# A step's tokens transposed by a DMA instead of TensorE, and casts in memory cut into descriptors of 1024 elements

**Profile.** How to read it: one execution, slowest core, us unless ns; L and a number is a source line. 1 busy time by engine, 2 the same in 40 slices (tenths; PEclk the granted TensorE clock), 3 DMA queues, 4 the chain that set the end, 5 groups by cost and what they waited for, 6 DMA issues and landing times.

```text
span 1575.3 us, 19051 instructions; the slowest of 8 cores (1547.8 to 1575.3 us)
## 1 busy us (share of the span) xinstructions
PE 1189.2 (75%) x6405; PEld 552.9 (35%) x6405; DVE 643.4 (41%) x1252; ACT 519.8 (33%) x568; POOL 257.4 (16%) x286
## 2 busy tenths in 40 slices
PE   0477789697644998983984999998999899998000
PEld 0233233232211443431442555554455455554000
DVE  4138578687866736210110222221222122221588
ACT  1137978779843531110110111111111111111112
POOL 3000000000000010100021333332333233321431
PEclk9799999898865999995996999998999999999555
DMA  9999999999974777596776456389449711956894
GB/s 249 148 106 111 108 115 105 124 119 121 182 127 107 157 171 131 117 118 107 115 158 98 144 194 155 78 235 312 110 96 291 277 47 54 317 212 240 275 338 160
DMA packets 60365, 253.13 MB, mean 161 GB/s; under 512 B 25103, under 2 KB 25487, under 8 KB 53008
## 3 DMA queue, kind: packets, MB, share of 16 engines
q0 software_dynamic: 38288, 176.72, 62.2%
q1 hardware_dynamic: 19680, 71.00, 12.3%
q10 hardware_dynamic: 2304, 4.20, 0.7%
HBM read 554.30 MB, written 110.36 MB: 422 GB/s over the span
## 4 chain that ended last, share of the span: by engine, by line
PE 56%; DMA 16%; DVE 11%; ACT 6%; issue 5%; DVEq 4%; another core or an unknown queue 1%; POOL 0%; ACTq 0%; POOLq 0%; SPq 0%
PE po L750 11%; PE pg L720 10%; PE pu L726 10%; DMA wbuf<-wb,idxw 7%; ACT arg L825 4%; PE po L688 4%; PE psc L520 4%; DMA ysh_d<-yo 3%; PE pu L676 3%; PE pg L669 3%; PE pq L493 3%; DMA wrtb<-wrt 2%; DMA xm_d<-xm 2%; PE pq L504 2%; DVE arg L986 2%
## 5 line engine op out<-in xcount | busy, mean ns | idle before, releaser
L825 ACT ACTIVATE arg<-arg 128x2048 bf16<-128x2048 bf16 x128 | 237.5, 1900 | 44.9 <-DVE arg L986 44.7
L883 ACT ACTIVATE sg<-pg 128x512 bf16<-128x512 f32 x161 | 92.0, 572 | 417.4 <-PE pg L720 257.3
L720 PE MATMUL pg<-wbuf,xT 128*128 128x512 bf16 (+1 forms) x936 | 206.2, 363 | 24.0 <-DMA wbuf<-wb,idxw 22.9
L395 POOL DMA_INDIRECT wbuf<-wb,idxw x148 | 147.2, 994 | 433.5 <-PE pu L726 253.4
L750 PE MATMUL po<-wbuf,hT 128*128 128x512 bf16 x858 | 199.0, 389 | 17.8 <-DMA wbuf<-wb,idxw 17.8
L726 PE MATMUL pu<-wbuf,xT 128*128 128x512 bf16 (+1 forms) x936 | 205.2, 362 | 0.0
L520 PE MATMUL psc<-arg,vspb 128*16 128x512 bf16 x512 | 147.0, 417 | 75.1 <-ACT arg L825 74.6
L1402 DVE TENSOR_TENSOR hb<-sg,pu 128x512 bf16<-128x512 bf16 (+1 forms) x117 | 75.3, 643 | 314.0 <-PE pu L726 314.0
L890 ACT ACTIVATE yo<-po 128x512 f32<-128x512 f32 x110 | 65.4, 597 | 337.0 <-PE po L750 230.6
L986 DVE TENSOR_TENSOR arg<-pjw,qw 128x2048 bf16<-128x2048 bf16 x128 | 154.4, 1223 | 47.4 <-PE psc L520 44.0
L750 PEld LDWEIGHTS po<-wbuf,hT 128*128 128x128 bf16 x858 | 85.5, 100 | 125.3 <-issue 29.3
(11 more groups left out here) (186 smaller groups left out, 1047.4 us busy)
## 6 DMA issues: line engine op xcount, KB each, us to landing
wb<-wp POOLq DMA_DIRECT2D x12, 2048.0 KB, 166.8
eo_d<-yo SPq DMA_DIRECT2D x39, 512.0 KB
wb<-wp POOLq DMA_DIRECT2D x6, 2816.0 KB, 179.4
wbuf<-wp POOLq DMA_DIRECT2D x6, 2048.0 KB, 19.4
wb<-wp POOLq DMA_DIRECT2D x6, 1536.0 KB, 153.7
wbuf<-wp POOLq DMA_DIRECT2D x3, 2816.0 KB, 47.7
x<-x SPq DMA_DIRECT2D x4, 2048.0 KB, 23.0
x_d<-x SPq DMA_DIRECT2D x16, 512.0 KB, 31.9
```

What stands on the lines that cost most here:

```text
L395: e.indirect_dma_start(out=wbuf[b][:, PBASE[q]:PBASE[q] + PIECE[q]], out_offset=None, in_=d_wb[q][0:n * 128, :], in_offset=bass.IndirectOf ...
L720: r = e.matmul(pg[n % 2][:, 0:w], xT[j % 2][:, k * 128:(k + 1) * 128], wbuf[buf_of(j)][:, o:o + w], start=(k == 0), stop=(k == HC - 1))
L825: e.activation(arg[n % NARG][:], arg[n % NARG][:], AF.Tanh).then_inc(S["s_tanh"], 1)
```

**Timings so far.**

| what | before |
|---|---|
| time, median of 3 runs | 1564.33 us (1560.33 to 1716.29) |
| span of the profiled execution, slowest core | 1575.3 us |
| spans of the eight cores in it | 1547.8 to 1575.3 us |
| PE busy | 1189.2 us (75%) |
| DVE busy | 643.4 us (41%) |
| ACT busy | 519.8 us (33%) |
| POOL busy | 257.4 us (16%) |
| DMA packets | 60365, 253.13 MB |
| share of 16 engines' span: GpSimd's queue q0 | 62.2% |
| share of 16 engines' span: q1 | 12.3% |

**Computes.**

```python
# x: [2048, 1024] per core
def local_attention(x, w1, w2, v):           # K = 16 neighbours
    q, proj = x @ w1, pad(x) @ w2
    score = tanh(proj[:, idx] + q[:, None]) @ v
    return einsum('tk,tkh->th', softmax(score), pad(x)[idx])

def moe(x, w_router, wg, wu, wd, wg_s, wu_s, wd_s):   # E = 8, top 2, I = 1408
    cw = normalised_top2(softmax(x @ w_router.T))
    eo[e] = (silu(x @ wg[e]) * (x @ wu[e])) @ wd[e]
    return sum_e cw[:, e] * eo[e] + (silu(x @ wg_s) * (x @ wu_s)) @ wd_s

x = x + layernorm(local_attention(layernorm(x), ...))
x = x + layernorm(moe(layernorm(x), ...))
```

**Change tried.** SyncE issues a DMA transpose from `xs[j % 3]` to `xT[j % 2]` for each step. The first two are issued ahead of the stores of blocks 14 and 15 of the shared expert, and that of step j ahead of the store of block j-2 of the steps, once all gate and up products of step j-2 are done. The eight transposes of each step on TensorE, the copy on VectorE, and their semaphores are gone. `gather(s + 3)` waits for the transpose of step s to land. The casts in memory get `max_dma_last_dim=4096` (bytes of float32), so that a descriptor holds 1024 elements; the casts into SBUF (`cast_in`) have had 1024 elements in a row already.

```diff
@@ sync_program
+            def turn_x(j):
+                if j == 0:
+                    e.wait_ge(S["t_u"], 2 * IC)
+                    e.wait_ge(S["t_lg"], 1)
+                if j >= 2:
+                    e.wait_ge(S["t_u"], N0 + 3 * (j - 1))
+                e.wait_ge(S[f"ld_xs{j % 3}"], 16 * (j // 3 + 1))
+                e.dma_start_transpose(out=xT[j % 2].rearrange("p (c t) -> p c t", t=128),
+                                      in_=xs[j % 3][:]).then_inc(S[f"ld_xt{j % 2}"], 16)
+
             for m in range(M1):
+                if M0 - 2 <= m < M1 - 2:
+                    turn_x(m - M0 + 2)
                 e.wait_ge(S["s_y"], 2 * (m + 1))
@@ gpsimd_program: cast, and cast_last in the same way
                 e.dma_start(out=d_wb[q][rows, :].rearrange("p (c j) -> (p c) j", j=1024),
-                            in_=d_wp[q][rows, :].rearrange("p (c j) -> (p c) j", j=1024)).then_inc(
-                    S[sem], 16)
+                            in_=d_wp[q][rows, :].rearrange("p (c j) -> (p c) j", j=1024),
+                            max_dma_last_dim=4096).then_inc(S[sem], 16)
...
                 if s + 3 < NJ:
-                    e.wait_ge(S["t_xs"], s + 1)
+                    e.wait_ge(S[f"ld_xt{s % 2}"], 16 * (s // 2 + 1))
                     gather(s + 3)
@@ tensor_program
-            def x_transpose(j):
-                e.wait_ge(S[f"ld_xs{j % 3}"], 16 * (j // 3 + 1))
...
-                for c in range(HC):
-                    r = e.transpose(ptx[:, c * 128:(c + 1) * 128],
-                                    xs[j % 3][:, c * 128:(c + 1) * 128], idb[:])
-                r.then_inc(S["t_xs"], 1)
...
             for j in range(NJ):
-                e.wait_ge(S["v_xt"], j + 1)
+                e.wait_ge(S[f"ld_xt{j % 2}"], 16 * (j // 2 + 1))
...
                 h_transpose(j, 0)
-                if j + 1 < NJ:
-                    x_transpose(j + 1)
                 gate_up(j, 2)
@@ vector_program
-            def x_evict(j):
-                e.wait_ge(S["t_xs"], j + 1)
-                e.tensor_copy(xT[j % 2][:], ptx[:, 0:H]).then_inc(S["v_xt"], 1)
```

More of the change, by code:

```diff
@@ L83 @@
     "t_rk", "v_pos", "st_xm0", "st_xm1", "st_xm2", "st_xm3", "st_xm4", "st_xm5", "v_tab", "v_xs0", "ld_iota", "v_ohc", "t_lst", "v_lst", "t_sel", "v_idx",
-    "t_g", "t_u", "s_silu", "v_h", "t_o", "s_y", "t_tr", "v_ht", "t_xs", "v_xt",
+    "t_g", "t_u", "s_silu", "v_h", "t_o", "s_y", "t_tr", "v_ht", "ld_xt0", "ld_xt1",
     "st_y0", "st_y1", "ld_xs0", "ld_xs1", "ld_xs2",
@@ L357, in cast_last @@
                 e.dma_start(out=d_wb[q][r0:r0 + 32, :].rearrange("p (c j) -> (p c) j", j=1024),
-                            in_=d_wp[q][r0:r0 + 32, :].rearrange("p (c j) -> (p c) j", j=1024)).then_inc(
-                    S["cv_6"], 16)
+                            in_=d_wp[q][r0:r0 + 32, :].rearrange("p (c j) -> (p c) j", j=1024),
+                            max_dma_last_dim=4096).then_inc(S["cv_6"], 16)
             def cast_in(b, row, q, sem):
@@ L752, in down @@
                     r.then_inc(S["t_o"], 1)
-            def x_transpose(j):
-                e.wait_ge(S[f"ld_xs{j % 3}"], 16 * (j // 3 + 1))
[L756 to L759, removed]
-                for c in range(HC):
-                    r = e.transpose(ptx[:, c * 128:(c + 1) * 128],
-                                    xs[j % 3][:, c * 128:(c + 1) * 128], idb[:])
-                r.then_inc(S["t_xs"], 1)
-            x_transpose(0)
             for j in range(NJ):
-                e.wait_ge(S["v_xt"], j + 1)
+                e.wait_ge(S[f"ld_xt{j % 2}"], 16 * (j // 2 + 1))
                 gate_up(j, 0)
@@ L1437, in vector_program @@
                 pass
-            x_evict(0)
             for j in range(NJ):
@@ L1448, in vector_program @@
                         h_evict(j, 0)
-                        if j + 1 < NJ:
-                            x_evict(j + 1)
                     if ch == 2:
```

**After the run.** The edit cost 5.0% of the run time.

The kernel became slower. The ratio of after to before is 1.0495, 95% interval 1.0441 to 1.0549; the median of the four runs after is 1647.52 us. The ratio leaves out each kernel's runs that were over 1.5% above its fastest one (1668.39 us after, 1685.04 and 1716.29 us before), so it compares 1635.14, 1642.39 and 1652.64 us with 1560.33 and 1564.33 us.

A forecast was written before the change was run, and what follows sets the result against it. From the shared expert to the last step TensorE was taken to set the pace, except where a DMA holds it. The sum was 1564 - 30 - 17.5 + 6, about 1522 us, range 1490 to 1600 us.

The forecast's parts named there:

- The store of the shared expert's output that waits behind long cast descriptors: Third group of the shared expert: ScalarE waits 36.1 us for one store; descriptors of 1024 elements return about 30 us.
- No slower casts: Casts in memory, cut to 1024 elements, get no slower; casts into SBUF with such rows move 2048 KB in 19.4 us.
- Eight transposes hold TensorE for 0.45 us of a step: In the steps: removing TensorE's eight transposes saves 0.45 us for each of 39, 17.5 us.
- The wait for the third step's weights stays: Third step: the wait of 22.5 us stays, as the queue still has two casts to move after the shared expert.
- An allowance of 5 to 10 us for late transposes, 6 us in the sum: In the steps: DMA transposes, issued some 15 us ahead, may be late behind weight loads, costing 5 to 10 us.
- The case against itself: Expert changes and cast steps: transposes land after 25 to 30 us, about 1610 us; slower by over 2% had chance 0.20.

**Why the prediction was wrong.**

**Main cause of the outcome.** The kernel became slower, 1635 to 1653 us where it took 1560 to 1564 us, because the tokens' DMA transposes land too late when a new expert's weights are being loaded: the late ones in the chains of waits of two cores landed 22 to 48 us after their issue, and they have one step, 15 us, to do it. TensorE then stands still: 77.5 us in all on the mean core and 113.7 us on the slowest one, where before it never waited for tokens for more than 1.2 us. With the gathers of weights all but emptied, these waits were 1.3 us at most on any core (one run, 1517.5 us), so the weights are what the transposes lose against. With the transposes put back on TensorE and only the cast descriptors short, the kernel took 1551.0 us against 1566.4, ratio 0.992; with the DMA transposes alone it took 1681.2 us. The loss is all theirs.

**Why they are late.** A transpose has 1056 packets, 66 for each of 16 engines. A load of one expert's weights is four gathers of 128 rows of 12 to 22 KB, by the kernel's code, which is 4 * 128 / 16 = 32 rows for each engine. The engines serve the two queues in turn: in 28 us with both in flight, GpSimd's queue had 864 packets and SyncE's 866, with a plain copy of as many pieces in the transpose's place. So a DMA of 66 packets for each engine is through only when the load is. A plain copy of the same bytes in rows of 2 KB, 9 packets for each engine, waited 4.1 us in the mean; cut into pieces of 256 bytes, 65 for each engine, it waited 42.8 us, and its slowest ones took 33 to 40 us to land. About half of the transpose's excess, (42.8 - 4.1) / (77.5 - 4.1), is thereby shown to come from the number of pieces.

The other half comes with the transposing itself, and part of what it does is in the traces: beside it the weights' own packets are held up. During the five late transposes in the slowest core's chain of waits the DMA engines moved 143 to 298 GB/s, during the two cut copies of over 25 us in that core's chain 345 and 406 GB/s; and 60 to 118 of the weights' packets on each core took over 3 us, against at most 2 with the cut copy. As the two queues take turns, the transpose pays for each packet that is held up. Why a transpose holds them up stays open, and so does the share of a third thing seen with it, that it holds its issuing engine for up to 25.2 us where the cut copy takes 0.6 us at its median.

The Trainium skill, "DMA: Bandwidth & Descriptors", section "Queues, rings and completion order", states that a DMA engine goes round the queue rows that have work, one packet from each. The 864 and 866 packets of the two queues agree with it. The Trainium skill, "Advanced Engine Details and Errata", section "X-Bar Transpose (TRN2)", has transposes as fast as regular DMAs. In quiet this case comes near it: the fastest transposes landed after 3.0 us and the fastest plain copies of as many pieces after 2.9 us. Beside a load of weights it shows otherwise, 77.5 us of waits against 42.8 us for the plain copy of as many pieces and 4.1 us for the one in rows of 2 KB.

Point by point:

- **The store of the shared expert's output that waits behind long cast descriptors: right in mechanism, too large.** About 30 us were to come back once the descriptors were short. With short cast descriptors alone TensorE's wait for evicted blocks of the shared expert fell from 35.6 to 16.5 us on one core, as the stores still took some 16 us where the longest had taken 40.6, and the kernel gained 13 to 15 us. That the descriptors were what held the store is borne out by the packets: while it was in flight the two queues took turns, 100 packets to 99, and the casts' packets held 27 KB in the mean before and 2 KB after.
- **No slower casts: right.** The waits for weights with short descriptors alone were those of before within a few us (21.2 and 17.8 us against 24.1 and 14.1 us on core 6).
- **Eight transposes hold TensorE for 0.45 us of a step: right in size, not in worth.** A step went from 15.3 to 14.87 us, which is the 0.45 us. But with hardly any late tokens, in the kernel with the plain copy, the time was 1549.9 us against 1551.0 us with TensorE's transposes, ratios 0.988 and 0.992 with overlapping intervals; 17.5 us had been put into the sum. Core 7 took 15 us less for the steps, core 6 only 6 us, as it reached the weights sooner and waited for them.
- **The wait for the third step's weights stays: right**, 20.9 us and before 20.6 us on the slowest core.
- **An allowance of 5 to 10 us for late transposes, 6 us in the sum: wrong, and this is the step that failed.** TensorE's waits for transposed tokens were 35.5 to 113.7 us on the eight cores. The case against itself that the prediction gave had the mechanism: a transpose cut into many small descriptors that each wait behind a packet of the weights. It was too small in size: 25 to 30 us from issue to landing, waits of 10 to 15 us some eight times, about 1610 us. On the slowest core the late landings in its chain of waits took 30 to 48 us, and it waited nine times, up to 21.9 us. It also counted the steps with casts among the late ones; with the gathers of weights emptied and those casts kept, TensorE hardly waited. A slower kernel had been given a chance of 0.20.
- **What a wait costs was left out.** On the slowest core 113.7 us of waits came, 17.5 us of transposes and 23.0 us of waits for evicted blocks (35.3 - 12.3) went; that leaves 73.2 us, and its span grew by 89.1 us. A part of the difference is the clock: across two waits the granted clock averaged 0.79, after 1.00 in the stretch before, and eight products took 2.96 us in place of 1.89. How large that part is was not worked out.
- **The slowest core counts.** Waits for tokens differ by core, from 35.5 to 113.7 us, presumably with the way in which each core's tokens fall to the experts, which was not tried; the metric takes the core with the longest time, in this execution the one that waited longest.

**What to carry to other kernels.**

In this kernel a DMA's latency beside other traffic went with the number of pieces that it was cut into, not with its bytes alone: count them, and the pieces on the queues beside it, before giving it a deadline. Here 256 KB in 1056 packets missed a deadline of 15 us beside loads of weights, so that TensorE stood still for up to 27.1 us at a time, and with the same bytes in 144 packets it was 6.5 us at most. And look at what a DMA does to the traffic beside it: here the transposes slowed the loads that they shared the engines with, and so themselves. Moving 0.45 us of work per step off a busy engine is worth at most that, and a DMA that takes its place puts the whole latency on the path once it is late. Where a change has two independent halves, time each: here one gained 0.8% and the other lost over 7%.

**What the runs showed that was not expected.**

- Short descriptors cost the casts nothing that could be seen: 2048 KB in memory landed after a median of 160.1 us instead of 166.8 us, with 27424 more packets on the queue, and the stores of the attention beside them landed after a median of 12.5 us instead of 31.9 us. From the page of after:

```profile
wb<-wp POOLq DMA_DIRECT2D x12, 2048.0 KB, 160.1
...
x_d<-x SPq DMA_DIRECT2D x16, 512.0 KB, 12.5
```

- The issue of a DMA transpose held SyncE for up to 25.2 us (core 4), against 1.2 us at its median; that of a plain copy of as many pieces took 0.6 us at its median and never over 1.3 us.
- GpSimd, which now waits for the transpose before it gathers the next tokens, stood 114.1 us in ten such waits on core 6, but that order of waits did no harm by itself: with the plain copy, which has it too, the kernel was under the time of before.
